# An adaptive-norm transformer layer on one core: a separate order of work for each engine, with other tilings of the maximum, the normalisation and the up projection

**Profile.** How to read it: one execution, slowest core, us unless ns; L and a number is a source line. 1 busy time by engine, 2 the same in 40 slices (tenths; PEclk the granted TensorE clock), 3 DMA queues, 4 the chain that set the end, 5 groups by cost and what they waited for, 6 DMA issues and landing times.

```text
span 340.5 us, 4684 instructions
## 1 busy us (share of the span) xinstructions
PE 275.5 (81%) x1696; PEld 190.4 (56%) x1696; DVE 245.1 (72%) x443; ACT 127.3 (37%) x197; POOL 122.0 (36%) x94
## 2 busy tenths in 40 slices
PE   1689177687878799898799998988979898847894
PEld 0276025572125589776267788733658773436893
DVE  6226245999699999965999998269998717896222
ACT  1003010244762103298721143996201499420120
POOL 6006200636940234146604342474133045215303
PEclk9979859977599989999999999999978999977999
DMA  7992899735260000752201119310030000001001
GB/s 213 404 387 93 109 119 330 323 98 61 51 92 2 0 34 3 95 77 36 62 0 52 44 28 126 40 47 31 2 93 0 4 3 33 0 0 64 0 0 63
DMA packets 19358, 27.39 MB, mean 80 GB/s; under 512 B 3328, under 2 KB 12672, under 8 KB 18824
## 3 DMA queue, kind: packets, MB, share of 16 engines
q1 hardware_dynamic: 19336, 27.10, 33.4%
HBM read 16.92 MB, written 2.11 MB: 56 GB/s over the span
## 4 chain that ended last, share of the span: by engine, by line
DVE 35%; PE 25%; issue 19%; POOL 10%; DMA 5%; ACT 3%; SPq 2%; POOLq 0%; DVEq 0%
DVE z_sb L669 8%; PE gen_ps L859 8%; DVE mx L637 6%; PE gen_ps L757 4%; PE sc_ps L791 2%; DVE h_t L598 2%; DMA wmod_sb<-in_wmod 2%; DVE z_sb L671 2%; DVE o_sb L673 2%; DVE z_sb L664 2%; SPq L350 2%; DVE shuf L612 2%; DVE o_sb L666 2%; DVE o_lo L679 2%; PE sc_ps L787 2%
## 5 line engine op out<-in xcount | busy, mean ns | idle before, releaser
L859 PE MATMUL gen_ps<-h_t,wmod_sb 128*128 128x128 f32 x512 | 61.6, 281 | 2.4 <-issue 1.5
L859 PEld LDWEIGHTS gen_ps<-h_t,wmod_sb 128*128 128x128 f32 x512 | 60.4, 197 | 5.1 <-DVE a_t L707 2.8
L637 DVE TENSOR_REDUCE mx<-sc_ps 128x4 f32<-128x1024 f32 (+1 forms) x48 | 57.2, 1214 | 0.9 <-PE sc_ps L791 0.8
L491 ACT ACTIVATE probs<-sc_ps 128x1024 f32<-128x1024 f32 x48 | 46.2, 1022 | 11.7 <-PE sc_ps L816 9.8
L422 POOL TENSOR_SCALAR_AFFINE_SELECT probs<-probs 128x2048 f32<-128x2048 f32 x16 | 32.3, 2019 | 37.6 <-ACT probs L491 37.6
L787 PE MATMUL sc_ps<-mask_sb,ident_sb 128*128 128x256 bf16 (+1 forms) x96 | 31.4, 327 | 15.3 <-DVE mx L637 11.5
L408 POOL TENSOR_TENSOR raw<-raw,rope_sb 128x512 f32<-128x512 f32 (+1 forms) x12 | 15.1, 1258 | 53.6 <-DVE shuf L612 53.6
L757 PE MATMUL gen_ps<-h_t,wq_sb 128*128 128x256 f32 x128 | 30.7, 397 | 2.3 <-DVE h_t L598 2.3
L707 DVE SCALAR_TENSOR_TENSOR a_t<-gen_ps,b_sb,act_s 128x128 f32<-128x128 f32 x32 | 9.7, 345 | 29.6 <-ACT act_s L532 29.5
L532 ACT ACTIVATE act_s<-gen_ps,b_sb 128x128 f32<-128x128 f32 x32 | 10.0, 364 | 51.4 <-PE gen_ps L859 51.3
L838 PE MATMUL pv_ps<-probs,v 128*32 128x512 f32 x192 | 26.1, 639 | 3.1 <-DVE o_sb L666 1.5
(11 more groups left out here) (86 smaller groups left out, 499.3 us busy)
## 6 DMA issues: line engine op xcount, KB each, us to landing
wmod_sb<-in_wmod SPq DMA_DIRECT2D x12, 512.0 KB, 11.3
q_st<-pieces SPq DMA_DIRECT2D x24, 128.0 KB, 5.0
wmod_sb<-pieces SPq DMA_DIRECT2D x24, 128.0 KB, 4.4
x_sb<-in_x SPq DMA_DIRECT2D x4, 512.0 KB, 9.8
wmod_sb<-in_w SPq DMA_DIRECT2D x1, 2048.0 KB, 13.9
gate_sb<-gate_dram SPq DMA_DIRECT2D x8, 256.0 KB, 3.6
out<-x_sb SPq DMA_DIRECT2D x8, 256.0 KB, 2.0
k_st<-pieces SPq DMA_DIRECT2D x24, 64.0 KB, 2.9
```

The lines of the kernel that those rows point to most:

```text
L491: nc.scalar.activation(probs[:, n % 3, j:j + 2], sc_ps[:, j:j + 2], ACT.Exp, scale=DH ** -0.5).then_inc(exp_done, 1)
L637: nc.vector.reduce_max(mx[:, qt, part * heads:(part + 1) * heads], sc_ps[:, 2 * (s % 2):2 * (s % 2) + 2].rearrange("p b n -> p (b n)").rea ...
L859: last = nc.tensor.matmul(bank[:, s * S + m * P:s * S + (m + 1) * P], w12_sb[:, k, col:col + P], h_t[1][:, k, t * P:(t + 1) * P], start=(k ...
```

**Timings so far.**

| what | value |
|---|---|
| time, median of 3 runs | 340.31 us (339.74 to 341.88) |
| span of the profiled execution | 340.5 us |
| PE busy | 275.5 us (81%) |
| DVE busy | 245.1 us (72%) |
| ACT busy | 127.3 us (37%) |
| POOL busy | 122.0 us (36%) |
| mean granted TensorE clock | 0.924 |

**Computes.**

```python
mod = (_silu(c) @ wmod).reshape(4, 6, 1, 512)
sa, ca, ga, sb, cb, gb = mod[:, 0], mod[:, 1], mod[:, 2], mod[:, 3], mod[:, 4], mod[:, 5]
ga = (2 * (ga >= 0) - 1) * jnp.maximum(jnp.abs(ga), 0.25)      # gb likewise
h = _layernorm(x) * (1 + ca) + sa
x = x + ga * attn(h)         # rope on q and k, causal softmax(q k / 4) v, then @ Wo
h = _layernorm(x) * (1 + cb) + sb
x12 = h @ w12.T + b12
x1, x2 = jnp.split(x12, 2, axis=-1)
x = x + gb * ((silu(x1) * x2) @ w3.T + b3)
```

**Modification.** Each engine gets a list of its own (PE_ORDER, DVE_ORDER, ACT_ORDER, POOL_ORDER, SP_ORDER), and each kind of step has a semaphore that counts its completions. The maximum is taken for blocks of 32 queries of the four heads of a group (128 partitions), each against only the keys up to that block's end; queries in `q_st` are laid out accordingly. The row sums in the result of `pv` are turned with 32x32 transposes, so that the reciprocal works on one value for each query and head, and a second transpose spreads it over the rows. The up projection uses two-piece fp32r products over both tiles (256 columns); `w12` and `h2` are split into high and low pieces on ACT and POOL for it. Scale and shift after the layer norm move from DVE to ACT. Score steps hand over two banks at a time, the buffer `probs` has five half units instead of three whole ones, and the pieces of q and k are sent out piece by piece, each as soon as it is there.

```diff
-FIRST = "ln.1.0.0 ln.1.0.1 mods.0.0 xn.1.0.0 ..."     # one list, walked by all engines
-SCHEDULE = make_schedule()
+MAXES = [[(0, 0, 8), (1, 0, 8)]]                       # (block of 32 queries, first key head, key heads) in each bank
+for blk in (2, 3):
+    MAXES.append([(blk, 0, 4), (blk, 4, 4)])
+for blk in (4, 5, 6, 7):
+    for first in (0, 4):
+        MAXES.append([(blk, first, 2), (blk, first + 2, 2)])
+PE_ORDER = """
...
+    up.2.1 up.2.2 wo.3.1 up.2.3 tr.2.3.0 tr.2.3.1 dn.2.0 dn.2.1 up.3.0 up.3.1 up.3.2 up.3.3 dn.3.0 dn.3.1
+PE, DVE, ACTE, POOL, SP = [steps(t) for t in (PE_ORDER, DVE_ORDER, ACT_ORDER, POOL_ORDER, SP_ORDER)]
...
 # SP
-    sp.wait_ge(mid_ready, n + 1)
-    sp.wait_ge(low_ready, n + 1)
+    src = ({0: "high", 1: "mid", 2: "low"}[p], b, i)
+    sp.wait_ge(*after(*src))
...
 # POOL
+    elif kind == "wlo":
+        nc.gpsimd.tensor_tensor(lo, full, hi.bitcast(F32), ALU.subtract).then_inc(done[kind], 1)
+    elif kind == "h2lo":
+        nc.gpsimd.tensor_tensor(h2_lo[:, :, w], h2_f[:, :, w], h2_hi[:, :, w].bitcast(F32), ALU.subtract).then_inc(done[kind], 1)
-    pool.wait_ge(exp_done, 2 * (n + 1))
-    v = probs[:, n % 3].rearrange("p j (g q) -> p (j g) q", q=P)
+    pool.wait_ge(*after("exp", b, u, c))
+    v = probs[:, probs_slot(b, u, c)].rearrange("p j (i g q) -> p j i g q", i=NI, g=G)
...
 # ACT
+    elif kind == "h":
+        for c in range(KC):
+            ins = nc.scalar.activation(dst[:, c, t * P:(t + 1) * P], bank[:, c * P:(c + 1) * P], ACT.Identity,
+                                       bias=shift_sb[:, w - 1, c, b:b + 1], scale=scale_sb[:, w - 1, c, b:b + 1])
+    elif kind == "hi":
+        nc.scalar.copy(h2_hi[:, :, w], h2_f[:, :, w]).then_inc(done[kind], 1)
...
 # DVE
-    for c in range(KC):
-        ins = nc.vector.tensor_scalar(h_t[which - 1][:, c, t * P:(t + 1) * P], bank[:, c * P:(c + 1) * P],
-                                      scale_sb[:, which - 1, c, b:b + 1], shift_sb[:, which - 1, c, b:b + 1],
-                                      ALU.mult, ALU.add)
-    nc.vector.reduce_max(mx[:, qt, part * heads:(part + 1) * heads],
-                         sc_ps[:, 2 * (s % 2):2 * (s % 2) + 2].rearrange("p b n -> p (b n)").rearrange("p (h k) -> p h k", k=kw),
-                         AX.X).then_inc(max_done, 1)
+    w = QB * (blk + 1)
+    ins = nc.vector.reduce_max(top[:, v0:v0 + 2 * n, blk % NI].rearrange("p (k v) -> p k v", k=2),
+                               banks[:, :, 0:n * w].rearrange("p k (v c) -> p k v c", c=w), AX.X)
-    for c in range(2):
-        nc.vector.scalar_tensor_tensor(z_sb[:, w], pv_ps[1][:, w], halves_sb[:, 0:1], z_sb[:, w], ALU.mult, ALU.add)
-        nc.vector.scalar_tensor_tensor(o_sb[:, n % 2, w], pv_ps[1][:, w], halves_sb[:, 1:2], o_sb[:, n % 2, w], ALU.mult, ALU.add)
-        nc.vector.reciprocal(z_sb[:, w], z_sb[:, w])
-        nc.vector.stream_shuffle(z_sb[:, w], z_sb[:, w], SWAP)
-        nc.vector.tensor_tensor(o_sb[:, n % 2, w], o_sb[:, n % 2, w], z_sb[:, w], ALU.mult)
+    nc.vector.transpose(zt[:], pv_ps[h][:])                      # zt, for h = 0 and 1
+    nc.vector.reciprocal(rz[:, :, h], zt[:].rearrange("p (c r) -> p c r", r=32)[:, :, 16 - 16 * h])
+    nc.vector.scalar_tensor_tensor(kept[:], pv_ps[1][:], halves_sb[:, 1:2], kept[:], ALU.mult, ALU.add)     # oc
+    nc.vector.transpose(zt[:], rz[:].unsqueeze(3).to_broadcast([P, TW // 32, NH, 16]))
+    nc.vector.tensor_tensor(o, kept[:].rearrange("p (i g q) -> p i g q", i=NI, g=G),
+                            zt[:].rearrange("p (i g q) -> p i g q", i=NI, g=G), ALU.mult)
...
 # PE
-    nc.tensor.matmul(heads[:, :, qt * P:kw], ident16_sb[:], mask16_sb[:].unsqueeze(1).to_broadcast([P, per_bank, P]),
-                     start=True, stop=False, skip_group_check=True)
-    for i in range(per_bank):
-        v, g = divmod((part * 2 + k) * per_bank + i, G)
-        last = nc.tensor.matmul(heads[:, i], q_st[b % 2][0:PR, v, g, qt * P:(qt + 1) * P], k_st[0:PR, b % 2, v, 0:kw], ...)
+    blk, v0, nv = MAXES[s][k]
+    w = QB * (blk + 1)
+    nc.tensor.matmul(heads[:, :, w - QB:w], ident16_sb[:], mask16_sb[:].unsqueeze(1).to_broadcast([P, nv, QB]),
+                     start=True, stop=False, skip_group_check=True)
+    for v in range(nv):
+        last = nc.tensor.matmul(heads[:, v], q_st[b % 2][0:PR, t, v0 + v, blk % NI], k_st[0:PR, b % 2, v0 + v, 0:w], ...)
-    for m in range(2):
-        col = s * M + (2 * i + m) * P
-        for k in range(KC):
-            last = nc.tensor.matmul(bank[:, s * S + m * P:s * S + (m + 1) * P], w12_sb[:, k, col:col + P],
-                                    h_t[1][:, k, t * P:(t + 1) * P], start=(k == 0), stop=(k == KC - 1))
+    col = slice(s * 512 + m * P, s * 512 + (m + 1) * P)
+    for k in range(KC):
+        nc.tensor.matmul(half, w12_hi[:, k, col], h2_hi[:, k], start=(k == 0), stop=False)
+        nc.tensor.matmul(half, w12_lo[:, k, col], h2_hi[:, k], start=False, stop=False)
+        last = nc.tensor.matmul(half, w12_hi[:, k, col], h2_lo[:, k], start=False, stop=(k == KC - 1))
...
```

More of the change, by code:

```diff
@@ L19 @@
 NPIECE = 3
[L21 to L26, removed]
+TW = G * P
+PAIRS = [(0, 2), (0, 1), (0, 0), (2, 0), (1, 0), (1, 1)]
 PR = DH * len(PAIRS)
 SR = PR + NPIECE
-MSTEPS = [(qt, part) for qt in range(NT) for part in range((qt + 1) * P * NV * G // 1024)]
-NM = len(MSTEPS)
-NM0 = sum(1 for qt, part in MSTEPS if qt == 0)
 UNITS = [(qt, h, kt) for qt in range(NT) for h in range(NH) for kt in range(qt, -1, -1)]
 NU = len(UNITS)
-MASKED = [qt == kt for qt, h, kt in UNITS]
@@ L38 @@
[L38 to L61, removed]
@@ L62 @@
-"""
[L63 to L69, removed]
@@ L96 @@
-SCHEDULE = make_schedule()
[L97 to L103, removed]
+FIRST_PV = [[UNITS.index((qt, h, qt)) for h in range(NH)] for qt in range(NT)]
+LAST_PV = [[UNITS.index((qt, h, 0)) for h in range(NH)] for qt in range(NT)]
+MAXES = [[(0, 0, 8), (1, 0, 8)]]
@@ new lines, with steps @@
+"""
+def steps(text):
+    out = []
+    for word in text.split():
+        kind, *numbers = word.split(".")
+        out.append((kind, *[int(i) for i in numbers]))
+    return out
+PE, DVE, ACTE, POOL, SP = [steps(t) for t in (PE_ORDER, DVE_ORDER, ACT_ORDER, POOL_ORDER, SP_ORDER)]
+NTH = {}
+BY_KIND = {}
+for engine_order in (PE, DVE, ACTE, POOL, SP):
+    for step in engine_order:
+        same = BY_KIND.setdefault(step[0], [])
+        NTH[step] = len(same)
+        same.append(step)
+GEN = [e for e in PE if e[0] in ("mods", "modt", "tr", "q", "kv", "mt", "wo", "up", "dn")]
@@ new lines, with gen_readers, score_reader @@
+SCORE = [e for e in PE if e[0] in ("mx", "st")]
+GATED = [e for e in DVE if e[0] in ("gwo", "gdn")]
+def gen_readers(step):
+    kind, *at = step
+    if kind == "mods":
+        return [("mrow", *at)] if at[0] < 2 else [("gates",)]
+    if kind == "kv":
+        return [("raw", at[0], 2), ("vev", *at)]
+    return [({"modt": "modc", "tr": "h", "q": "raw", "mt": "mtc", "wo": "gwo", "up": "at", "dn": "gdn"}[kind], *at)]
+def score_reader(step):
+    return ({"mx": "mxr", "st": "exp"}[step[0]], *step[1:])
@@ L112, in sb, with under @@
             return ctx.enter_context(nc.sbuf_tensor(name, shape, dt))
+        def under(name, shape, dt=F32):
+            with nc.sbuf_tensor(name, shape, dt) as t:
+                return t
         def ps(name, shape, dt=F32):
@@ L121, in build @@
         x_sb = sb("x_sb", [P, B, NT, D])
[L122 to L128, removed]
+        wmod_sb = [under("wmod0_sb", [P, 2, KC, D])]
+        w12_f = under("w12_f", [P, KC, 2 * D])
+        w12_lo = sb("w12_lo", [P, KC, 2 * D], F32R)
+        w12_hi = sb("w12_hi", [P, KC, 2 * D], F32R)
+        wmod_sb.append(under("wmod1_sb", [P, 2, KC, D]))
+        w3_f = under("w3_f", [P, MC, D])
+        w3_lo = sb("w3_lo", [P, MC, D], F32R)
+        w3_hi = sb("w3_hi", [P, MC, D], F32R)
+        wmod_sb.append(under("wmod2_sb", [P, 2, KC, D]))
+        q_st = [sb(f"q_st{1 - i}", [P, NT, NKV, NI, P], BF16) for i in range(2)][::-1]
+        wo_f = under("wo_f", [P, G, D])
+        wo_lo = sb("wo_lo", [P, G, D], F32R)
+        wo_hi = sb("wo_hi", [P, G, D], F32R)
         wq_sb = sb("wq_sb", [P, KC, G, P])
@@ L131, in build, with first @@
         wv_sb = sb("wv_sb", [P, KC, P])
-        wo_hi, wo_lo = sb("wo_hi", [P, G, D], F32R), sb("wo_lo", [P, G, D], F32R)
-        w12_sb = wmod_sb[0][:].rearrange("p s k n -> p (s k n)").rearrange("p (k n) -> p k n", k=KC)
-        gb3_sb = sb("gb3_sb", [P, D])
+        with ExitStack() as early:
+            def first(name, shape):
+                return early.enter_context(nc.sbuf_tensor(name, shape, F32))
+            modrow = first("modrow", [64, 2, D])
+            g_sign, g_rows = first("g_sign", [64, D]), first("g_rows", [64, D])
+            b3_rows, gb3_rows = first("b3_rows", [64, D]), first("gb3_rows", [64, D])
+        h2_f = under("h2_f", [P, KC, S])
+        h2_lo = sb("h2_lo", [P, KC, S], F32R)
+        h2_hi = sb("h2_hi", [P, KC, S], F32R)
+        a_t = under("a_t", [P, MC, S])
```

(160 more changed lines are left out.)

1010 lines of the change are left out of this document (450 added, 560 removed).

**Effect.** Change in run time: -11.3%.

| | before | after |
|---|---|---|
| time, median | 341.10 us | 302.73 us |
| ratio, 95% interval | | 0.887 (0.882 to 0.892) |
| span of the profiled execution | 340.5 us | 299.6 us (its own time 301.31) |
| PE busy | 275.5 us (81%) | 246.9 us (82%) |
| DVE busy | 245.1 us (72%) | 203.8 us (68%) |

A forecast was written before the change was run, and what follows sets the result against it. The prediction took PE as the bound once DVE was relieved: of the 250 us between a nearly fixed head and tail, 50 us would go, giving about 288 us from 341.10, range 271 to 307.

The forecast's parts named there:

- PE and DVE share the bound; with DVE relieved PE is the bound: Middle of the kernel: PE and DVE bound it in turns; after the change PE alone does, near 88% busy there.
- the forecast's stretch: The 250 us between the first 50 us and the last 40 us, where 50 us were expected to go.
- The new normalisation takes 27 us of work off DVE: Normalisation on DVE: small reciprocals and four 512-wide passes a tile replace the old passes, an estimated 27 us net.
- DVE falls by about 65 us: DVE's busy time over the whole kernel: from 245 to near 180 us.
- The forecast's own three terms (21.5, 14 and 27): Work leaving DVE, in us: modulation (scale and shift) to ACT 21.5, maximum about 14, normalisation 27 net.
- POOL's added work: Work that POOL takes on: about 15 us, with POOL staying under half the span.
- The up projection saves 16 us of PE: Up projection on PE: f32 matmuls make 58 us, the two-piece form 42 us, so 16 us less.
- The first 50 us and the last 40 us shrink little: Loads, first projection and stacking at the start, the last batch's chain at the end: latency that shrinks little.
- ACT takes about 30 us more: ACT takes the modulation and the split pieces, about 30 us, and stays under half the span.
- The rival: five fixed orders stall: Cross-engine waits stall where steps outlast their place in the lists, eating the gain, near 348 us; slower given 0.04.
- its two named places: Where stalls were feared: ACT's modulation between transpose and matmul, and the split of w12 coming late.

**Why the prediction was right.**

**Main cause.** The kernel became 38 us faster because VectorE (DVE) was relieved, above all by the new normalisation, under orders laid for the shorter steps. With the normalisation alone put back the changed kernel took 337.8 us against 302.7 (ratio to the kernel before 0.988 against 0.887), 35 us more. Scale and shift put back on VectorE alone cost 11 us, the maximum over all keys 5 us, the three together 59 us. The up projection put back to f32 cost nothing (301.9 us). These are prices within the new orders and not shares of the 38 us: one by one they add to 51 us, and the old work as a whole is slower under the new orders (356.6 us) than under the old one (341 us).

**PE and DVE share the bound; with DVE relieved PE is the bound, busy near 88% of the time between the first 50 us and the last 40 us.** Right in the main. From the end of the first batch's attention to the end of the last one's (the middle) the time fell from 190 to 154 us with PE busy 89% of both, while DVE's busy time there fell from 155 to 117 us. Behind the first batch's attention PE does act as a bound: with the up projection back in f32 PE was busy 8.8 us longer there, and that part took 7 us more. But the forecast's stretch held the first batch too, where PE was busy 71%; over both, from 48 to 258 us, it was 84.5%.

**The new normalisation takes 27 us of work off DVE.** The size of the work was right (60.3 to 33.7 us). Its price in the new orders was higher: 25 us of it put back cost 35. DVE works through its list in order, so the 6.8 us that the old form takes after the last product with v, in one piece, come ahead of the next maxima, and the output projection waits too (PE stood idle 12.7 us ahead of it with the old form, 0.4 with the new one). The new form leaves 3.1 us there, since one half is turned ahead and the reciprocal of 16 columns takes 0.25 us where one of 256 takes 1.74 us. The difference, 3.7 us, would make 30 us if each of the 8 tiles pays it; that each does was not shown. Along with it the granted clock fell (mean 0.899 with the old normalisation, 0.918 without), and the same 1,688 matmuls kept PE busy 11.6 us longer. Of the 30 us by which the middle grew with the old form, PE was idle for 21.6 and busy for 8.4. The cheap reciprocal and the half that is turned ahead came and went together, so which of them is worth more stays open.

**DVE falls by about 65 us.** Too much: it fell by 41 us. The forecast's own three terms (21.5, 14 and 27) add to 62.5, and the three parts did give what the trace of before promised (21.5 for scale and shift, 13 for the maximum, 26.6 for the normalisation). But some 23 us came back in operations that the change left alone: the splitting of the maximum (11.7 to 23.2 us), the rotation and the splitting of q and k (30.8 to 40.6 us) and the normalised rows (12.6 to 14.1 us), all reading SBUF, the on-chip memory that POOL reads as well. Other groups fell by 7 us, the low pieces of the attention result above all (10.4 to 6.5 us). In the splitting of the maximum, three operations of 0.18 or 0.19 us took 2.26 to 2.29 us, one for each 2.4 us subtraction that POOL ran just then; with POOL idle the same chain of five took 1.05 us and not 8.1. Reductions from the matmul banks did not grow (1.21 and 1.22 us for 1,024 columns before and after).

The Trainium skill, SBUF — State Buffer, section "Who interferes with whom", says that a VectorE operation with two inputs in SBUF contends with a GpSimd operation that reads SBUF, that one in a mode that uses both ports contends with GpSimd too, and that on this chip a `tensor_reduce` never does. The trace agrees: 0.19 us became 2.29 us, and the reduction, which here reads the matmul banks, kept its 1.22 us.

The forecast put POOL's added work at 15 us (it was 24) and priced it as free, because POOL was under half busy. The price could be read in the trace of before, where one step of the same chain, 0.17 us elsewhere, ended with POOL's subtraction:

```profile
62.23 4.51 POOL L431 TENSOR_TENSOR wo_lo<-probs,wo_hi 128x2048 fp32r<-128x2048 f32 x1
...
63.23 3.54 DVE L653 TENSOR_SCALAR m<-mx 128x32 bf16<-128x32 f32 x1
```

Not all of the 23 us comes from the added work. With the up projection in f32, and so without the split of w12, the splitting of the maximum fell back from 23.2 to 14.0 us, but the rotation group stayed at 39.8 us; with all the new work under one common list it took 30.2 us, as before. That part came with the new orders; which operation of POOL stands in its way there was not traced.

**The up projection saves 16 us of PE.** Mis-sized: 96 matmuls of 256 columns take 11.5 us and the f32 form 13.97 us in the last batch, 2.5 us a batch, an estimated 10 us in all (12 against the 58 us of the kernel before). And on balance none of it reached the end: the split of w12 which it needs occupies POOL during the first batch, just when DVE splits the maximum of the first tile. With the f32 form the first batch's last product with v began at 97 us, with the two-piece form at 104 us, as in the kernel before; behind it the two-piece form was 7 us shorter.

**The first 50 us and the last 40 us shrink little.** Right: 53 to 48 us and 47 to 42 us. Of the 50 us forecast for the 250 us between these two (head and tail) 31 came: the middle gave 36, and the first batch's stretch, which was to shrink too, grew from 51 to 56 us. That is where the likeliest time, 288 us, was missed. It is by luck that the miss is not larger: head and tail gave 10 us where the forecast had about 2, and what the head owes to which part of the change was not measured.

**ACT takes about 30 us more.** It took 12.6 us more. The forecast left out what falls away: ACT loads its function tables 10 times in place of 20, at 1.28 us each, and the second copy of the attention result (5.5 us) is gone. The loads follow the order of work: under one common list the new work has 20 again.

**The rival: five fixed orders stall.** The rival was that steps longer than their place in the lists allows would eat the gain, ending near 348 us. For this change it did not come true, and its two named places were not the weak ones in the way it said: scale and shift cost 11 us more when moved back from ACT to DVE, and the split of w12 hurt through POOL's clash with DVE. But it named a true danger. The old work (f32 up projection, the three VectorE parts) under the new orders took 356.6 us, slower than the kernel before; the new work under one common list took 371.0 us, with DVE waiting 59.8 us for ACT in the up steps. So orders and work go together: neither without the other gave a gain in these runs, and the 38 us can't be divided between them. How much of the 371 us is owed to that one list, mapped by hand, stays open, as does what a list fitted to the new durations would reach. The other parts of the change (five half units of `probs`, pieces sent out one by one, banks handed over in pairs) were not put back on their own.

**What to carry to other kernels.**

Price a step on an engine that works in order by how long it holds that engine at the place where others wait, not by its share of busy time: here 25 us of work, which raised the busy time by 18.5 us, were worth 35. Before moving work to an idle GpSimd (POOL), look which VectorE operations run at that moment and read SBUF: here five short steps took 8.1 us in place of 1.05. After changing the length of steps, an order fitted to the old lengths can cost more than the change gains: the three longer VectorE steps cost 59 us under the new orders, where the whole change had gained 38.
